# First norm and projection of a transformer in chunks of 512 tokens, its weights rounded during tokenisation, expert-weight peaks taken in later stages

## The chip, the cores and the metric

The kernel runs on one core of a Trainium2 chip. The metric is the device time of one execution in microseconds (us). Engines are named as in the profile: PE is the matrix engine (PEld its weight loads), DVE the vector engine, ACT the scalar engine, POOL the GpSimd engine, SP the queue that issues most transfers. Each engine works through its own list of instructions in order; semaphores tie the lists together.

## The reference

Eight images are cut into 2048 tokens of 192 features (three levels of patches, gathered along a Hilbert curve, each with a linear map, then a fused one). Two layers follow; each adds an attention and a mixture of eight experts to the running state. The change touches the tokenisation and the first attention, whose every tensor is quantised with one scale for the whole tensor:

```python
def fake_quant(x, bits=BITS):
    qmax = float(2 ** (bits - 1) - 1)
    scale = jnp.maximum(jnp.max(jnp.abs(x)), 1e-08) / qmax
    q = jnp.clip(jnp.round(x / scale), -qmax, qmax) * scale
...
h = _L0_tok_ref(x, W0, b0, W1, b1, W2, b2, Wf, bf, idx0, idx1, idx2)
h = h + _L0_attn_ref(_layernorm(h, axis=-1), w_in, w_out)
h = h + _L0_ffn_ref(_layernorm(h, axis=-1), router_w, w1, w2)
...
# inside _L0_attn_ref
wq_in = fake_quant(w_in)
wq_out = fake_quant(w_out)
qkv = jnp.einsum('bsd,ed->bse', x, wq_in)
q = fake_quant(to_heads(q))      # k and v the same
```

A scale per tensor means that nothing may be rounded before the largest magnitude of the whole tensor is known.

## The kernel before

The program is a chain of blocks. Between two blocks all five engines meet at a barrier, so a block lasts as long as its slowest engine. Within a block the order of each engine's work is written out by hand.

**Tokenisation (`tokenise`).** POOL issues 42 indirect gathers, one after another; the last 32 (L256) fetch the finest patches in two halves of 16. DVE reorders each half (the copy at L383), PE transposes and multiplies, ACT empties the accumulators, DVE adds the result to the state `h` and takes statistics (`bn_stats`, L396). Between these, DVE takes the peaks of 16 pieces of the first layer's expert weights, which SP streams through three buffers (`tokw_stage`; `Weigher.weigh`, L127). At the end `offer` (L154) reduces the peaks, POOL spreads the result over the partitions (L160, `partition_all_reduce`) and `scales` (L168 to L171) forms the two scales.

**First norm (`layer_norm`).** DVE forms mean and spread of all 16 tiles of 128 tokens and normalises them (L428), PE transposes them in eight groups (L439), ACT copies the groups to `xnT` (L450). This is a block of its own.

**Projection (first block of `attention0`).** The weights `w_in` and `w_out` are loaded at its start. ACT writes the high half of the tokens in f16 (L562); DVE takes the peak of `xnT` (L588) and of both weights (L590, L591), writes the low half of the tokens (L596), waits for POOL's `partition_all_reduce` (L530) and rounds the weights (L486 to L604). PE then makes 24 groups: 16 of q and k with 512 tokens each (L545), eight of v (L553). ACT empties them (L567, L571), DVE takes their peaks (L610, L615). When all peaks are known, q and k are rounded and stored (`qk_d`), and v is rounded to `vi` (ACT L579, DVE L639).

**Scores, softmax, context.** In the block of the first score pass POOL rounds `xnT` (L688, L691) while DVE reads the score peaks (L704). In the context block DVE also takes the peaks of 16 pieces of the second layer's expert weights (L147).

**Output.** DVE rounds the context (L1075, L1076), PE multiplies by `wout`, ACT copies the product (L1052), DVE forms the batch norm (to L1107), ACT takes one square root in it (L1055) and rounds half of the result (L1057, L1060), PE transposes it back and DVE adds it to `h` (L1117 to L1123). The experts of the first layer follow.

Of the kernel before, what the change touches and what calls it, by code (L numbers as in the profile page):

```python
# [97 lines left out]
class Weigher:  # L98


    def __init__(self, c, a, tag, first, last, ctx, buffers=3, stage=None):
# [4 lines left out]
        self.stage = c.sb(f"{tag}_stage", [P, buffers, 2 * FF], F32, ctx) if stage is None else stage  # L106
        self.staged = [c.sem(f"{tag}_staged{b}") for b in range(buffers)]
        self.weighed, self.peaked, self.reduced = (c.sem(f"{tag}_{n}") for n in ("weighed", "peaked", "reduced"))

    def piece(self, n):  # L110

        m, e = self.pieces[n]
        src = self.a[MATRICES[m]][e]
        rows, width = src.shape
        return self.stage[0:rows, n % 3, 0:width], src, self.c.peaks[0:rows, m, e:e + 1]

    def load(self, sp):
        for n in range(len(self.pieces)):
            if n >= 3:
                sp.wait_ge(self.weighed, n - 2)  # L120
            dst, src, _ = self.piece(n)
            sp.dma_start(dst, src).then_inc(self.staged[n % 3], 16)

    def weigh(self, dve, n):
        src, _, out = self.piece(n)
        dve.wait_ge(self.staged[n % 3], 16 * (n // 3 + 1))
# [47 lines left out]
def tokenise(c, a, scratch, out, st):  # L174
# [5 lines left out]
    with ExitStack() as s:  # L180
# [35 lines left out]
        weigher = Weigher(c, a, "tokw", 0, 2, s)  # L216
# [8 lines left out]
        with nc.Block() as block:  # L225

            @block.sync
            def _(sp):
# [3 lines left out]
                for dst, name in consts:  # L232
                    sp.dma_start(dst, a[name]).then_inc(loaded, 16)
                sp.wait_ge(zeroed, 1)
# [5 lines left out]
                weigher.load(sp)  # L240
# [4 lines left out]
            def _(pool):  # L245
# [12 lines left out]
                weigher.reduce(pool)  # L258
# [94 lines left out]
            def _(dve):  # L353
# [10 lines left out]
                for n in range(2):  # L364
                    weigher.weigh(dve, n)
# [6 lines left out]
                for n in range(2, 5):  # L372
                    weigher.weigh(dve, n)
# [4 lines left out]
                for n in range(5, 10):  # L378
                    weigher.weigh(dve, n)
                left = list(range(10, len(weigher.pieces)))  # L380
                for half in range(2):
                    dve.wait_ge(gathered0[half], 16 * GP)
                    nc.vector.tensor_copy(r0[:, half].rearrange("p b (j f) -> p b j f", j=GP),  # L383
                                          g0[:, half].rearrange("p j (b f) -> p b j f", b=B)).then_inc(ordered, 1)
                    if half == 0:
                        for n in left[0:2]:
                            weigher.weigh(dve, n)
                    for m in range(4):
# [8 lines left out]
                        if half == 0:  # L397
# [6 lines left out]
def layer_norm(c, tag, xnT, xn, st):  # L404

    nc = c.nc
    with ExitStack() as s:
        mv = c.sb(f"{tag}_mv", [P, NT, 2], F32, s)  # L410
        sd = c.sb(f"{tag}_sd", [P, NT], F32, s)
        rs = c.sb(f"{tag}_rs", [P, NT], F32, s)
        pt = c.ps(f"{tag}_pt", [DC, 4, 512], F32, s)
        chain, spread, rooted, normed, turned, kept = (
            c.sem(f"{tag}_{n}") for n in ("chain", "spread", "rooted", "normed", "turned", "kept"))
        with nc.Block() as block:

            @block.vector
            def _(dve):
                steps = Chain(dve, chain)  # L420
                for t in range(NT):
                    last = nc.vector.bn_aggr(mv[:, t, :], st[:, t, :])
                steps.link(last)
                nc.vector.tensor_scalar(rs[:], mv[:, :, 1], EPS, None, ALU.add).then_inc(spread, 1)
                dve.wait_ge(rooted, 1)
                steps.link(nc.vector.reciprocal(rs[:], sd[:]))
# [5 lines left out]
            def _(pe):  # L432
                for g in range(NT // 2):
                    pe.wait_ge(normed, 2 * g + 2)
                    if g >= 4:
                        pe.wait_ge(kept, g - 3)
# [2367 lines left out]
```

## Time and profile before

| what | value |
|---|---|
| median of 3 timed runs | 1155.05 us (1152.61 to 1155.29) |
| profiled execution, its own time | 1150.68 us |
| span of that execution's trace | 1148.9 us |
| PE, DVE, ACT, POOL busy | 758.2, 767.1, 593.1, 337.1 us |
| mean granted PE clock | 0.739 of full |

All times below are read in the trace of the profiled execution, in us from the start of its span. An entry in brackets with an arrow is the idle time of the engine just before the instruction and what ended it; "PEq" with a line there is the meeting of the engines between two blocks.

### The profile page before, as it was taken

How to read it: one execution, taken by the hardware profiler on the slowest of the kernel's cores; microseconds unless marked ns; L12 is line 12 of the kernel's file. 1: busy time of each engine (PE TensorE's matmuls, PEld its weight loads, DVE VectorE, ACT ScalarE, POOL GpSimd, SP SyncE). 2: the span in 40 equal slices, each digit the busy share in tenths (PEclk: the TensorE clock that was granted, in tenths of full speed). 3: DMA queues.
4: the chain of work that ended last, by engine and by line, in shares of the span. 5: the costliest groups of instructions: out<-in, count | busy, mean ns of one | idle time of the engine just before them, and what ended most of it. 6: DMA issues, size and time to landing. Idle time of an engine off the chain costs nothing. (4 is left out here: it accounts for less than half of the span.)

```text
span 1148.9 us, 20594 instructions
## 1 busy us (share of the span) xinstructions
PE 758.2 (66%) x6943; PEld 545.2 (47%) x6944; DVE 767.1 (67%) x1425; ACT 593.1 (52%) x1090; POOL 337.1 (29%) x257
## 2 busy tenths in 40 slices
PE   3746386453488212029999939783776697999994
PEld 2444243221366202018998625331444355788873
DVE  4657798999599788864544336793887885444431
ACT  1233301999677314505555419662884661666652
POOL 6700150000000000024777433464001201477652
PEclk9757655555699655559999959755556699999998
DMA  7700311000342006712443264481000851233331
GB/s 227 241 21 1 76 28 27 15 21 0 133 166 97 1 1 238 260 38 54 59 61 52 37 206 162 151 319 49 2 2 4 302 205 55 36 56 55 52 46 15
DMA packets 57522, 102.43 MB, mean 89 GB/s; under 512 B 9138, under 2 KB 39166, under 8 KB 57450
## 3 DMA queue, kind: packets, MB, share of 16 engines
q1 hardware_dynamic: 41066, 84.93, 21.5%
q0 software_dynamic: 16384, 16.53, 9.5%
q8 instruction: 46, 0.75, 0.3%
q14 instruction: 26, 0.21, 0.1%
HBM read 74.15 MB, written 27.13 MB: 88 GB/s over the span
## 5 line engine op out<-in xcount | busy, mean ns | idle before, releaser
L1697 PE MATMUL m_pu<-m_xgT,m_w 128*128 128x256 f16 (+1 forms) x1380 | 155.8, 263 | 5.4 <-DVE m_xgT L1804 2.9
L1697 PEld LDWEIGHTS m_pu<-m_xgT,m_w 128*128 x1380 | 127.5, 99 | 28.4 <-issue 8.7
L664 PE MATMUL a_pp<-a_room 16*128 16x256 bf16 x384 | 90.0, 412 | 70.9 <-DVE a_v L759 43.1
L1716 PE MATMUL m_py<-m_w,m_hT 128*128 x1404 | 128.9, 248 | 1.0 <-DVE m_yo L1822 0.8
L1716 PEld LDWEIGHTS m_py<-m_w,m_hT 128*128 128x128 f16 x1404 | 111.0, 98 | 10.6 <-issue 2.2
L1804 DVE COPY m_xgT<-m_px 128x768 f16<-128x768 f16 (+1 forms) x46 | 22.9, 497 | 137.4 <-PE m_px L1687 137.4
L1773 ACT ACTIVATE m_pu<-m_pu,m_b,m_unit 128x256 f32<-128x256 f32 (+1 forms) x138 | 64.0, 507 | 73.6 <-PE m_pu L1697 72.2
L664 PEld LDWEIGHTS a_pp<-a_room 16*128 16x128 bf16 x384 | 48.3, 136 | 112.4 <-DVE a_v L759 53.6
L1812 DVE SCALAR_TENSOR_TENSOR m_hT<-m_pu,m_unit,m_hT 128x512 f16<-128x512 f32 (+1 forms) x138 | 85.8, 663 | 19.0 <-ACT m_hT L1766 18.9
L747 ACT ACTIVATE a_ex<-a_v,a_nb 128x256 bf16<-128x256 f16 x192 | 94.3, 492 | 7.3 <-DVE a_nb L771 7.3
L1657 POOL DMA_INDIRECT m_xg<-xn_d,m_token x70 | 69.9, 998 | 40.9 <-PE m_px L1687 21.0
L1766 ACT ACTIVATE m_hT<-m_pu,m_unit 128x512 f16<-128x512 f32 (+1 forms) x138 | 81.3, 632 | 0.0
L1665 POOL DMA_INDIRECT out_h<-m_yo,m_token x39 | 62.1, 1592 | 50.1 <-DVE m_yo L1822 35.9
L1777 ACT ACTIVATE m_pu<-m_pu,m_unit 128x512 f32<-128x512 f32 (+1 forms) x69 | 41.2, 597 | 68.0 <-PE m_pu L1697 67.4
L1665 POOL DMA_INDIRECT h_d<-m_yo,m_token x39 | 62.0, 1591 | 39.3 <-DVE m_yo L1822 27.0
L934 ACT ACTIVATE a_e<-a_pt,a_sc 128x1024 f32<-128x1024 f32 x48 | 51.9, 1114 | 12.6 <-PE a_pt L883 6.6
L759 DVE TENSOR_SCALAR a_v<-a_pp,a_sc 128x2048 f16<-128x2048 f32 x24 | 56.2, 2342 | 2.4 <-PE a_pp L664 2.4
L2044 POOL TENSOR_TENSOR hv_parts<-hv_raw,hv_parts 128x1536 f16<-128x1536 f32 (+1 forms) x16 | 43.6, 2730 | 45.5 <-ACT hv_raw L2039 37.0
L704 DVE TENSOR_REDUCE a_mxs<-a_pp 128x1 f32<-128x2048 f32 x24 | 52.8, 2282 | 1.8 <-PE a_pp L664 1.8
L1227 POOL DMA_INDIRECT m_xg<-xn_d,m_token x8 | 8.1, 1007 | 152.7 <-DVE m_token L1601 150.9
L2592 DVE SCALAR_TENSOR_TENSOR a_hl<-a_e,a_hl 128x1152 f16<-128x1152 f32 x32 | 42.5, 1355 | 11.5 <-ACT a_hl L2570 11.2
L1822 DVE TENSOR_SCALAR m_yo<-m_py,m_share 128x192 f32<-128x192 f32 x78 | 29.6, 413 | 25.5 <-PE m_py L1716 25.4
(397 smaller groups left out, 1656.1 us busy)
## 6 DMA issues: line engine op xcount, KB each, us to landing
tokw_stage<-in_m_w SPq DMA_DIRECT2D x8, 768.0 KB, 6.3
a_room<-in_m_w SPq DMA_DIRECT2D x8, 768.0 KB, 4.5
m_stage<-in_m_w SPq DMA_DIRECT2D x8, 768.0 KB, 4.9
hv_raw<-in_m_w SPq DMA_DIRECT2D x8, 768.0 KB, 6.2
w1h_d<-hv_parts SPq DMA_DIRECT2D x8, 768.0 KB, 4.0
m_w<-w1h_d SPq DMA_DIRECT2D x8, 768.0 KB, 8.8
tokw_stage<-in_m_w SPq DMA_DIRECT2D x8, 576.0 KB, 5.0
a_room<-in_m_w SPq DMA_DIRECT2D x8, 576.0 KB, 3.8
```

The source lines that it names most:

```text
L664: last = nc.tensor.matmul(pp[:, n % 2, j, qt * S:(qt + 1) * S], qkb[:, k % 2, h, qt * P:(qt + 1) * P], qkb[:, k % 2, H + h, :], start=True ...
L704: v.tensor_reduce(mxs[:, n:n + 1], pp[:, n % 2], AX.XY, ALU.max, apply_absolute_value=True).then_inc(read, 1)
L747: last = act.activation(ex[:, n % 2, r], v16t[:, n, r, :], ACT.Exp, bias=nbt[:, n, r:r + 1], scale=scale, accum_out=sumst[:, n, r:r + 1])
L759: v.tensor_scalar(v16t[:, n], pp[:, n % 2].rearrange("p j (t q) -> p (j t) q", q=S), col["f_s"], HALF, ALU.mult, ALU.add).then_inc(read, 1)
L934: act.activation(e[:, j], pt[:, j], ACT.Exp, scale=col["s_s"]).then_inc(raised[j], 1)
L1657: pool.indirect_dma_start(xg[:, m % 2, j, :], None, xn_d, bass.IndirectOffsetOnAxis(ap=token[:, n:n + 1], axis=0)).then_inc(got[m % 2], 16)
L1665: pool.indirect_dma_start(total_d, bass.IndirectOffsetOnAxis(ap=token[:, n:n + 1], axis=0), yo[:, m % 2, j, :], None, compute_op=ALU.add). ...
L1697: last = nc.tensor.matmul(pu[:, u, q // 2, (q % 2) * w:(q % 2 + 1) * w], w1e[:, wpart, tail * FF + q * P:tail * FF + (q + 1) * P], xgT[:, ...
L1716: last = nc.tensor.matmul(py[:, j * D:(j + 1) * D], hT[:, u, hpart, q * w + j * P:q * w + (j + 1) * P], w2e[:, wpart, q * D:(q + 1) * D], ...
L1766: act.activation(hT[:, u, 0, n * 2 * w:(n + 1) * 2 * w], pu[:, u, n, 0:2 * w], ACT.Identity, scale=unit[:, 1:2]).then_inc(hhigh, 1)
L1773: act.activation(pu[:, u, n, q * w:(q + 1) * w], pu[:, u, n, q * w:(q + 1) * w], ACT.Relu, bias=b1[:, bass.ds(e * FC + 2 * n + q, 1)], sca ...
L1812: last = v.scalar_tensor_tensor(hT[:, u, 1, third], pu[:, u, n, 0:2 * w], unit[:, 1:2], hT[:, u, 0, third], ALU.mult, ALU.subtract)
```

## The change

The rounding of `w_in` and `w_out` moves into the tokenisation block (new class `Projection`): SP loads both weights behind the constants, DVE takes their peaks there, POOL spreads these two peaks behind its last gather, and DVE rounds the weights ahead of the copy of the second half of gathers. The norm and the projection become one block. It works in four chunks of 512 tokens; the low half of the tokens is now formed from the transposed tile in PSUM, and peaks of each chunk are taken as it comes. The rounding of v moves to POOL in the score block. The peaks of the first layer's expert weights are taken in the context block (in place of the second layer's), and those of the second layer in the output block, on ACT, as sums of magnitudes.

```diff
 class Weigher:
+    def total(self, act, n):
+        src, _, out = self.piece(n)
+        act.wait_ge(self.staged[n % len(self.places)], 16 * (n // len(self.places) + 1))
+        act.activation(src, src, ACT.Abs, accum_out=out).then_inc(self.weighed, 1)
...
+class Projection:
+    def load(self, sp):
+        sp.dma_start(self.win, self.a["w_in"]).then_inc(self.loaded, 16)
+        sp.dma_start(self.wof, self.a["w_out"]).then_inc(self.loaded, 16)
...
+    def reduce(self, pool):
+        pool.wait_ge(self.peaked, 1)
+        pool.partition_all_reduce(self.peak[:, 0:2], self.top[:, 0:2], P, bass.bass_isa.ReduceOp.absmax)\
+            .then_inc(self.reduced, 1)
+    def whole(self, dve, link):
+        v, col = self.c.nc.vector, self.col
+        dve.wait_ge(self.reduced, 1)
+        link(v.tensor_scalar(self.sc[:, 0:2], self.peak[:, 0:2], 1e-8, 1.0 / QMAX, ALU.max, ALU.mult))
+        link(v.reciprocal(self.sc[:, 2:4], self.sc[:, 0:2]))
+        v.tensor_scalar(self.win, self.win, col["i_w"][0:DC], MAGIC, ALU.mult, ALU.add)
+        link(v.tensor_scalar(self.wof, self.wof, col["i_wo"][0:DC], MAGIC, ALU.mult, ALU.add))
+        v.tensor_scalar(self.wi, self.win, MAGIC, None, ALU.subtract)
+        v.tensor_scalar(self.wout[:], self.wof, MAGIC, None, ALU.subtract).then_inc(self.weighed, 1)
...
 # tokenise, POOL behind the gathers and DVE's last part
-                weigher.reduce(pool)
+                proj.reduce(pool)
...
                 for half in range(2):
+                    if half:
+                        proj.whole(dve, link)
                     dve.wait_ge(gathered0[half], 16 * GP)
...
-                        if half == 0:
-                            weigher.weigh(dve, left[2 + m])
-                weigher.offer(dve)
-                weigher.scales(dve, link)
...
 # attention0, first block, PE
+                    for g in range(4):
+                        turn_rows(g)
+                    for i in range(4):
+                        project(i)
+                        for g in (2 * i + 4, 2 * i + 5):
+                            if g < NT // 2:
+                                turn_rows(g)
...
 # the same block, DVE
+                    norm(0, 4)
+                    x_low(0)
+                    x_low(1)
+                    norm(4, 8)
+                    x_low(2)
+                    x_low(3)
+                    norm(8, NT)
+                    for i in range(4):
+                        x_peak(i)
+                        last = peaks_of(i)
+                        for g in (2 * i + 4, 2 * i + 5):
+                            if g < NT // 2:
+                                x_low(g)
...
 # score block, POOL behind the rounding of xnT
+                        nc.gpsimd.tensor_scalar(vf[:], vf[:], col["f_v"], MAGIC, ALU.mult, ALU.add)\
+                          .then_inc(xrounded, 1)
+                        pool.wait_ge(xrounded, 3)
+                        nc.gpsimd.tensor_scalar(vi[:], vf[:], MAGIC, None, ALU.subtract).then_inc(xrounded, 1)
+                        pool.wait_ge(xrounded, 4)
...
 # output block, SP, then ACT, then DVE's end
+                        weigher.load(sp, 0, 2)
+                        sp.wait_ge(rounded, 1)
+                        weigher.load(sp, 2)
...
+                        for n in range(8):
+                            weigher.total(act, n)
                         act.wait_ge(spread, 1)
                         act.activation(rt[:], rs[:], ACT.Sqrt).then_inc(rooted, 1)
+                        for n in range(8, 11):
+                            weigher.total(act, n)
                         act.wait_ge(inverted, 1)
...
+                        for n in range(11, 16):
+                            weigher.total(act, n)
...
+                        weigher.offer(dve)
+                        weigher.scales(dve, link)
```

On POOL, in the tokenisation block, the rows before are these (an `ISA` row without operands loads the code that the next row needs):

```order
L256 DMA g<-in_p,idx 128x24 x32
L160 ISA
L160 ISA scale<-peak 128x2 [waits tokw_peaked]
L225 UNCONDITIONAL_BRANCH
```

With the change they are these, `a_peak` being the peaks of the two weights:

```order
L311 DMA g<-in_p,idx 128x24 x32
L216 ISA
L216 ISA a_peak<-a_top 128x2 [waits a0i_peaked]
L280 UNCONDITIONAL_BRANCH
```

The place of the two rows is the same; what waits for them is now the rounding of the weights, which on DVE stands in front of the copy of the second half.

On DVE, in the norm and projection, the rows before run like this (norm, barrier, peak of all tokens, low halves, then the peaks of q and k):

```order
L428 TENSOR_SCALAR a_xn<-h,ln_mv,ln_rs 128x192 x15
L416 UNCONDITIONAL_BRANCH
L581 UNCONDITIONAL_BRANCH [waits barrier_Pool_Activation_PE_DVE_SP_release]
L588 TENSOR_REDUCE a_top<-a_xnT 96x1 [waits a0p_chain]
L596 SCALAR_TENSOR_TENSOR a_xs<-a_xnT,a_xs 96x2x512 [waits a0p_xhigh] x4
L602 TENSOR_SCALAR a_wi<-a_win 96x1152 [waits a0p_chain]
L610 TENSOR_REDUCE a_mx<-a_qk 96x1 [waits a0p_kept,a0p_chain]
```

With the change the same engine has this order up to the third chunk (`a_lpt` is the transposed tile in PSUM, `a_ctx` the buffer in which v lies):

```order
L629 TENSOR_SCALAR a_xn<-h,ln_mv,ln_rs 128x192 x3
L634 SCALAR_TENSOR_TENSOR a_xs<-a_lpt,a_xs 96x2x256 [waits a0p_xhigh] x2
L629 TENSOR_SCALAR a_xn<-h,ln_mv,ln_rs 128x192 x4
L634 SCALAR_TENSOR_TENSOR a_xs<-a_lpt,a_xs 96x2x256 [waits a0p_xhigh] x2
L629 TENSOR_SCALAR a_xn<-h,ln_mv,ln_rs 128x192 x8
L641 TENSOR_REDUCE a_mxx<-a_xnT 96x1 [waits a0p_copied]
L649 TENSOR_REDUCE a_mx<-a_qk 96x1 [waits a0p_kept] x4
L654 TENSOR_REDUCE a_mx<-a_ctx 128x1 [waits a0p_kept] x2
L634 SCALAR_TENSOR_TENSOR a_xs<-a_lpt,a_xs 96x2x256 [waits a0p_xhigh] x2
L641 TENSOR_REDUCE a_mxx<-a_xnT 96x1 [waits a0p_copied]
```

The barrier between norm and projection and the rounding of the weights are gone from the list, and the low halves stand between the norms.

On ACT, in the output block, eight pieces now stand ahead of the square root, and the load of its table stands behind them:

```order
L1120 ACTIVATE a_y<-a_py 96x512 [waits a0y_multiplied] x8
L130 ACTIVATE a_room,peaks<-a_room 128x1536 [waits a0n_staged0]
L130 ACTIVATE a_room,peaks<-a_room 128x1152 [waits a0n_staged1]
L130 ACTIVATE a_ctx,peaks<-a_ctx 128x1536 [waits a0n_staged2]
L130 ACTIVATE a_ctx,peaks<-a_ctx 128x1152 [waits a0n_staged3]
...
L1125 ACT_TABLE_LOAD
L1125 ACTIVATE a_rt<-a_rs 96x2 [waits a0y_spread]
```

Before, the table load and the square root followed the eight copies directly.

## Rows read from the trace of the kernel before

**Rows 1.** Windows: length; busy time and count of PE, PEld, DVE, ACT, POOL; clock, DMA share, GB/s.
```profile
82.00:97.00 15.00, 1.67 (x4) 0.85 (x5) 13.52 (x18) 3.91 (x5) 1.29 (x1) 0.56 0.13 39
...
101.00:117.00 16.00, 16.00 (x114) 11.24 (x113) 12.62 (x20) 11.24 (x21) 0.00 (x0) 1.00 0.00 1
692.00:732.00 40.00, 37.65 (x256) 19.41 (x254) 25.03 (x43) 38.47 (x46) 16.43 (x6) 1.00 0.57 207
```

**Rows 2.** Timeline of POOL, tokenisation: start, duration, instruction, idle before.
```profile
55.43 0.94 POOL L256 DMA_INDIRECT g<-in_p,idx  x1 [0.30 <-issue]
67.85 0.37 POOL L160 PARTITION_ALL_REDUCE scale<-peak  x1 [11.48 <-DVE peak L154]
```

**Rows 3.** Timeline of DVE, end of the tokenisation.
```profile
58.66 0.36 DVE L383 COPY r<-g 128x384 f32<-128x384 f32 x1
...
68.87 0.17 DVE L171 RECIPROCAL scale<-unscale 128x2 f32<-128x2 f32 x1
```

**Rows 4.** Timeline of DVE, norm and projection.
```profile
74.31 4.72 DVE L428 TENSOR_SCALAR a_xn<-h,ln_mv,ln_rs 128x192 f32<-128x192 f32 x16
...
82.69 4.42 DVE L588 TENSOR_REDUCE a_top<-a_xnT 96x1 f32<-96x4096 f32 x1
...
93.28 0.16 DVE L486 TENSOR_SCALAR a_sc<-a_peak 128x2 f32<-128x2 f32 x1
...
95.64 0.36 DVE L604 TENSOR_SCALAR a_wout<-a_wof 96x384 bf16<-96x384 f32 x1
...
98.01 0.68 DVE L610 TENSOR_REDUCE a_mx<-a_qk 96x1 f32<-96x512 f32 x1 [1.75 <-ACT a_qk L567]
...
113.34 5.13 DVE L615 TENSOR_REDUCE a_mx<-a_vf 128x1 f32<-128x384 f32 x8
118.51 0.18 DVE L618 TENSOR_REDUCE a_top<-a_mx 128x3 f32<-128x24 f32 x1
...
133.34 0.06 DVE L701 MEMSET a_half<- 128x1 f32 x1 [3.22 <-PEq L510]
```

**Rows 5.** Timeline of PE, projection.
```profile
95.33 16.75 PE L545 MATMUL a_pq<-a_xs,a_wi 96*96 96x512 f16 x64 [13.99 <-DVE a_wi L602]
111.92 5.44 PE L553 MATMUL a_pq<-a_wi,a_xs 96*128 96x192 f16 x64
```

**Rows 6.** Timeline of POOL around changes of its code: score block, second attention.
```profile
141.09 3.66 POOL L688 TENSOR_SCALAR a_xnT<-a_xnT,a_sc 96x4096 f32<-96x4096 f32 x1 [21.91 <-issue]
...
188.48 0.38 POOL L695 PARTITION_ALL_REDUCE a_peak<-a_top  x1 [29.53 <-DVE a_top L707]
...
732.21 0.37 POOL L160 PARTITION_ALL_REDUCE scale<-peak  x1 [5.93 <-DVE peak L154]
```

**Rows 7.** Instructions on `a_xs` by form: shortest, median, longest in ns; first and last start.
```profile
L2319 DVE SCALAR_TENSOR_TENSOR a_xs<-a_pt,a_xs x8: 677/679/687, 690.3 to 714.8; 96x512 f16<-96x512 f32 x8
```

**Rows 8.** Timeline of ACT, norm and projection.
```profile
76.16 0.59 ACT L450 ACTIVATE a_xnT<-ln_pt 96x512 f32<-96x512 f32 x1 [2.17 <-PE ln_pt L439]
...
99.02 0.59 ACT L567 ACTIVATE a_qk<-a_pq 96x512 f32<-96x512 f32 x1 [1.11 <-PE a_pq L545]
```

**Rows 9.** Timeline of ACT, output block, and the first expert-weight pieces behind it.
```profile
391.02 1.28 ACT L1055 ACT_TABLE_LOAD   x1
...
408.75 0.20 ACT L1055 ACTIVATE a_rt<-a_rs 96x2 f32<-96x2 f32 x1 [16.45 <-DVE a_rs L1100]
417.11 2.10 ACT L1057 ACTIVATE a_y<-a_y,a_magics,a_sc 96x2048 f32<-96x2048 f32 x1 [8.15 <-DVE a_sc L1111]
...
440.71 2.76 ACT L1266 ACTIVATE m_w<-m_stage,scale 128x1536 f16<-128x1536 f32 x2 [2.13 <-DMA m_stage<-in_m_w]
```

**Rows 10.** The page's DMA issues: count, KB each, median us from issue to landing.
```profile
tokw_stage<-in_m_w SPq DMA_DIRECT2D x8, 768.0 KB, 6.3
...
m_stage<-in_m_w SPq DMA_DIRECT2D x8, 768.0 KB, 4.9
```

**Rows 11.** Timeline of DVE, last statistics of the output block.
```profile
431.31 0.35 DVE L1123 BATCH_NORM_STATS2 stats<-h 128x6 f32<-128x192 f32 x1
```

More of the change, by code:

```diff
@@ L98, with __init__ @@
 class Weigher:
-    def __init__(self, c, a, tag, first, last, ctx, buffers=3, stage=None):
+    def __init__(self, c, a, tag, first, last, ctx, buffers=3, stage=None, places=None):
         self.c, self.a, self.first, self.last = c, a, first, last
@@ L114, in piece, with load @@
         rows, width = src.shape
[L115 to L120, printed above, removed]
-            dst, src, _ = self.piece(n)
-            sp.dma_start(dst, src).then_inc(self.staged[n % 3], 16)
+        return self.places[n % len(self.places)][0:rows, 0:width], src, self.c.peaks[0:rows, m, e:e + 1]
+    def load(self, sp, first=0, last=None):
+        buffers = len(self.places)
+        for n in range(first, len(self.pieces) if last is None else last):
+            if n >= buffers:
+                sp.wait_ge(self.weighed, n - buffers + 1)
+            dst, src, _ = self.piece(n)
+            sp.dma_start(dst, src).then_inc(self.staged[n % buffers], 16)
+    def total(self, act, n):
+        src, _, out = self.piece(n)
+        act.wait_ge(self.staged[n % len(self.places)], 16 * (n // len(self.places) + 1))
+        act.activation(src, src, ACT.Abs, accum_out=out).then_inc(self.weighed, 1)
     def weigh(self, dve, n):
         src, _, out = self.piece(n)
-        dve.wait_ge(self.staged[n % 3], 16 * (n // 3 + 1))
+        dve.wait_ge(self.staged[n % len(self.places)], 16 * (n // len(self.places) + 1))
         self.c.nc.vector.tensor_reduce(out, src, AX.X, ALU.max, apply_absolute_value=True)\
@@ L371, in _ @@
                                       g2[:].rearrange("p j (b f) -> p b j f", b=B)).then_inc(ordered, 1)
-                for n in range(2, 5):
-                    weigher.weigh(dve, n)
+                proj.peaks(dve, link)
                 dve.wait_ge(summed, 1)
@@ L538, in _ @@
                         if g >= 4:
[L539 to L550 removed]
+                            pe.wait_ge(copied, g - 3)
@@ L559, in _ @@
+                            last.then_inc(multiplied, 1)
+                    for g in range(4):
[5 more added lines that the diff above has]
+                                turn_rows(g)
                 @block.scalar
                 def _(act):
-                    for n in range(4):
-                        act.activation(xs[:, 0, :, n * 512:(n + 1) * 512], xnT[:, :, n * 512:(n + 1) * 512],
-                                       ACT.Copy, scale=XS).then_inc(xhigh, 1)
@@ L564, in _ @@
[L564 to L573 removed]
+                    act.wait_ge(spread, 1)
```

313 lines of the change are left out of this document (162 added, 151 removed).

## The prediction, made before the changed kernel ran

> **What bounds the kernel now.** I read the windows by stage first, then the timelines of the engines in the stages that the change touches. Every block ends at a barrier, so an edit is worth what it does to the engine that ends last in its block.
>
> In the tokenisation POOL's gathers set the pace: the last is issued at 55.43 and takes 0.94, to 56.37 [rows 2]. DVE's copy of that half starts at 58.66 with no wait in front, behind a piece of weights, so its data had come by then [rows 3]. The chain through PE and DVE then runs until offer and scales, which end at 69.04 [rows 3]. From POOL's reduction in them (67.85) that is 1.2, and DVE's step ahead of it about 0.3: 1.5 us for nothing but expert-weight scales [rows 2, 3].
>
> In norm and projection the engines take turns. PE is busy 1.67 of the 15 us from 82 to 97 [rows 1]; it waited 13.99 for the rounded weights and starts at 95.33 [rows 5]. DVE's last peak ends at 118.69 [rows 4]. From 101 to 117 PE is busy all the time at full clock, so PE bounds this second part [rows 1].
>
> **Part 1, the tokenisation's end.** The 16 pieces go, but only the 1.5 of offer and scales was on the path. New on the path is the rounding of the weights in front of the second copy: the same six instructions ran from 93.28 to 96.00, 2.7 us [rows 4]. It waits for POOL's two-column reduction, 0.37 [rows 2], with about 0.1 of handing over, and this waits for the load of its code (the operand-less row in front of it, behind the 32 gathers). Call that load L. Then the copy starts at 56.37 + L + 0.47 + 2.7 = 59.5 + L against 58.66, and the stage shifts by 0.9 + L - 1.5 = L - 0.6. Behind the waiting DVE stand the copy and the last accumulations, and PE and ACT wait for them.
>
> No row shows L by itself. It is bounded by 0 below. Above, the same load had the 11.48 idle us in front of 67.85 [rows 2]; in the second attention it fitted into 5.93 us [rows 6]. The opposite change of code, to elementwise work, is visible: POOL's first rounding starts at 141.09 although the block began at 133.34 [rows 4, 6], 7.8 us. I take L = 5.5, just under the 5.9 of the same load and nearest to the visible 7.8. Part 1 is +4.9, between -0.6 and +10.9.
>
> What the load is, the Trainium skill says (GPSIMD Engine Reference, Terminology): extended instructions live in libraries that are brought into the engine's memory at run time. The visible 7.8 fits that, and no figure is taken from there.
>
> **Part 2, norm and projection.** Up to the first norm nothing changes (DVE at 74.3). Then DVE has 16 norms, 4.7 [rows 4]; eight low halves of 0.68, 5.4, the same form from PSUM elsewhere [rows 7]; four token peaks, together the 4.4 of the whole one; 16 peaks of 0.68, 10.9; eight of 0.64, 5.1 [rows 4]. That is 30.5 us, 104.8 if it never waits. It does wait at the start. ACT got the first tile 1.26 us after its second norm (74.9 to 76.16), and takes 0.59 [rows 8]; so the first low half can start at about 76.9, where the four norms ended at 75.5: 1.4. The second pair of tiles costs 1.3 in the same way, and the second tile of each pair 0.2. That makes 107.9, and with two small reductions 108.2, against 118.69: -10.5.
>
> Does PE or ACT end later? PE starts the first chunk behind the fourth group of transposes, at about 80.9. At the lower clock a group of four matmuls takes 1.7 (0.59 and 1.11 at ACT [rows 8]). At full clock the 64 of q and k come in 13.8 (0.215 each) and the 64 of v in 5.44 [rows 5]; with about 3.2 for four groups of transposes that is 22.4, and the first 4 us at half rate add 2: 105.3. ACT has 40 instructions of 0.6 or less, at most 24 us from 76.2. So DVE ends last, by 2.9. POOL's reduction now has six columns: between 0.4, as the narrow ones [rows 2, 6], and the 1.29 for eight [rows 1], where 0.4 is already in the old path; I add 0.4. Two tiny scale steps leave the front of the rounding, -0.3. Part 2 is -10.4.
>
> **Part 3, what moves into cover.** Rounding v on DVE ended 3.22 us before the next block's first instruction at 133.34 [rows 4], so DVE was not the last engine (the last stores of q and k were under way) and taking 1.75 us off it gives nothing. On POOL, the two roundings of `xnT` lie between 141.09 and 158.95 (188.48 less 29.53), 17.9 us for 8192 elements a lane [rows 6]. The two of v have 6144: 13.4, or 21 if both went at the slower one's rate. They end at 172 to 180, then comes L, then the reduction, for which DVE is ready at 188.3 [rows 6]. At L = 5.5 that is covered; without the cover each us would count in full. The context block has the same pieces in the same sizes from other addresses: 0.
>
> **Part 4, the output block.** ACT takes 16 pieces. A piece of 1536 costs 1.38 (two in 2.76 [rows 9]), one of 1152 about 1.1; the accumulation is taken at nothing, bounded by one more pass, 1.4. The first four pieces are staged early, run from 392.3 to 397.3, and free the buffers one by one. A piece lands 4.9 us after its issue [rows 10], so pieces five to eight end between 400 and 404.5. Before, the table was loaded at 391.02, ahead of 16.45 us of idle; now it comes behind the eighth piece, 1.28 more, 405.8, against the square root at 408.75 [rows 9]. Three pieces fit into the 8.15 idle us in front of 417.11 [rows 9]; the last five run from 421.2 to about 428, before DVE's last statistics end at 431.66 [rows 11]. Only offer and scales are added at the end, +1.5 as above. If nothing covered the pieces, they would cost up to 20.
>
> A rule speaks against this cover. The row shows 1.28 for the load of the table [rows 9]. The Trainium skill (ScalarE: Activation LUTs, What ACT_TABLE_LOAD costs) adds a drain to it, 2.66 us a switch. By the row the square root has 2.9 us to spare, by the page 1.5; the sum is the same by both, but late pieces (a rival below) would cost 1.4 more by the page.
>
> **Sum.** +4.9 - 10.4 + 0 + 1.5 = -4.0 us. The profiled execution took 1150.68 (span 1148.9), so its counterpart would take 1146.7. It lies 4.4 below the median of the timed runs; from 1155.05 I forecast 1151.0, a gain of 0.35%. I count 0.3% (3.5 us) as the least that a measurement tells from no change.
>
> **Rivals.**
>
> *The load of POOL's code is cheap*, L from 0 to 2. For it: nothing excludes 0. Against it: the visible 7.8 the other way round [rows 6]. Part 1 is then about 0, the sum -9: 1146.
>
> *It is dear, 8 to 11 us*, as it is the first load of the program. For it: the row of the first load allows 11.48 [rows 2]. Against it: the same load later fitted into 5.93 [rows 6]. The sum is -1.5 to +1.5: 1155, no change that can be told.
>
> *PE stays at the lower clock through the chunks* (the slower side). In the new order PE pauses between its second and third group of transposes, and at times for ACT's buffers; before, it averaged 0.56 until 97 and stood at 1.00 from 101 on [rows 1], 5.7 us after its start. At 0.43 a matmul q and k take 27.3, v about 10.9, transposes 3.4: from 80.9 to 122.5, with the last peaks 124 against 118.7. The sum becomes +12: 1167. It decides from about 11 us of lower clock beyond the first 4: PE then ends at 110.8 and the total is back at no change. Against it: the second attention's projection, also in chunks, ran 40 us at 1.00 with PE busy 37.65 [rows 1].
>
> *The pieces come late in the output block.* If they land 6.3 us after issue, as in the tokenisation [rows 10], and one by one, the eighth ends near 408 and the square root slips by 0.5 to 2; with a pass of its own for the accumulation by up to 6. The sum is about -1: 1154.
>
> *Nothing is gained, as the projection was covered anyway:* excluded, since PE waited 13.99 us in it for the weights alone [rows 5].
>
> **Chances.** The sum's own case 0.42 (1148 to 1154), cheap load 0.20, dear load 0.20, late pieces 0.08, lower clock 0.10. Faster by over 0.3% (below 1151.6): 0.55, all of the cheap load and most of the own case; within 0.3%: 0.31; slower: 0.14, the clock and the worst of load and pieces together. The range is 1144 to 1159: down to a free load, up to a dear one with an output block that slips or a clock that rises late; about 2 in 10 stay outside.
>
> **What would show each step.** Part 1: POOL's first reduction starts at 62 and DVE's copy at about 65 with the rounding right in front. Part 2: 34 us from the first norm to the reduction of the peaks (74.31 to 118.69 was 44.4), PE's first projection 6.6 us behind the first norm, clock 1.00 from the second chunk on, DVE without a gap after the eighth norm. Part 3: POOL's last rounding well before the score peak. Part 4: ACT idle in front of the square root, the block longer by 1.5. The prediction is wrong if the load is far from 5.5, if PE's clock falls between chunks, or if ACT waits for pieces in front of the square root.

## The result: 1.0% faster, where 0.35% was forecast

In ten runs each, the changed kernel took 1140.18 us (1136.8 to 1144.14) and the kernel before 1151.4 (1148.22 to 1155.29). The ratio is 0.990, with a 95% interval of 0.9885 to 0.9924: 11 us faster. The direction was forecast, the size was not: -4.0 was predicted, and 1140 lies below the range. The forecast time of 1151.0 was counted from 1155.05, the median of three runs; that of ten is 1151.4. So of the 10.8 us between forecast and result 3.6 are the starting point, and the other 7.2 are the change. The profiled executions agree with the medians (span 1137.9 against 1148.9), so the 11.0 us can be looked for block by block.

A block starts on DVE with the first instruction behind the meeting of the engines. The table gives the distances between these starts in the two traces; before, the first two are 72.02 (below) and 133.34 [rows 4], after, 74.45 and 121.80:

| block | before | after | difference | predicted |
|---|---|---|---|---|
| tokenisation, to its end | 72.02 | 74.45 | +2.43 | +4.9 |
| norm and projection | 61.32 | 47.35 | -13.97 | -10.4 |
| scores and softmax | 170.62 | 170.65 | 0 | 0 |
| context | 72.62 | 72.63 | 0 | 0 |
| output | 56.77 | 57.88 | +1.11 | +1.5 |
| all that follows | 715.5 | 714.9 | -0.6 | 0 |

These are blocks of one execution each. In the kernel before, norm and projection ran partly at a lower granted clock than in another execution of the same blocks, by 2.0 us (see the fourth experiment), so of the 13.97 some 12 belong to the change.

**Tokenisation.** The timeline of POOL at its end, after the change: start, duration, instruction, idle time before.

```profile
55.37 0.94 POOL L311 DMA_INDIRECT g<-in_p,idx  x1 [0.30 <-issue]
62.20 0.37 POOL L216 PARTITION_ALL_REDUCE a_peak<-a_top  x1 [5.89 <-issue]
```

And the timeline of DVE from there over the whole norm and projection, after:

```profile
62.61 0.17 DVE L222 TENSOR_SCALAR a_sc<-a_peak 128x2 f32<-128x2 f32 x1 [11.06 <-POOL a_peak L216]
...
65.14 0.36 DVE L434 COPY r<-g 128x384 f32<-128x384 f32 x1
...
73.50 0.62 DVE L444 BATCH_NORM_STATS2 stats<-h 128x6 f32<-128x192 f32 x2
74.45 0.08 DVE L618 MEMSET a_mx<- 128x24 f32 x1 [0.33 <-PEq L280]
...
76.42 1.25 DVE L629 TENSOR_SCALAR a_xn<-h,ln_mv,ln_rs 128x192 f32<-128x192 f32 x4
78.89 0.69 DVE L634 SCALAR_TENSOR_TENSOR a_xs<-a_lpt,a_xs 96x512 f16<-96x512 f32 x1 [1.23 <-ACT a_xs L569]
...
87.72 2.46 DVE L649 TENSOR_REDUCE a_mx<-a_qk 96x1 f32<-96x512 f32 x4
90.09 1.00 DVE L654 TENSOR_REDUCE a_mx<-a_ctx 128x1 f32<-128x384 f32 x2
91.04 1.29 DVE L634 SCALAR_TENSOR_TENSOR a_xs<-a_lpt,a_xs 96x512 f16<-96x512 f32 x2
...
107.24 0.17 DVE L673 TENSOR_REDUCE a_top<-a_mx 128x3 f32<-128x24 f32 x1
...
121.80 0.06 DVE L759 MEMSET a_half<- 128x1 f32 x1 [4.24 <-PEq L498]
```

The load of POOL's code lasts from the end of the last gather (56.31) to 62.20, 5.89 us, and DVE waits for it with the rounding in front of its copy, which starts at 65.14. All this was predicted (62, 65). The end was not: before, DVE stood 2.99 us at the meeting behind its last instruction (the row below, of before); after, 0.33.

```profile
72.02 0.25 DVE L422 BATCH_NORM_AGGREGATE ln_mv<-stats 128x2 f32<-128x6 f32 x2 [2.99 <-PEq L225]
```

**Norm and projection.** From the first norm (76.42) to the reduction of the peaks (107.24) there are 30.8 us; predicted were 34, and before it was 44.2 (74.31 to 118.51) [rows 4]. DVE waits four times, 2.79 us in all, in front of the first four low halves (1.23 at 78.89, and 0.17, 1.22 and 0.17), and then for nothing until its peaks are done. Its groups say how long one step is: four peaks of q and k start at 87.72 and the next instruction at 90.09, 2.37, so 0.59 each; two peaks of v take 0.95. The timeline of PE, after:

```profile
82.80 5.82 PE L540 MATMUL a_pq<-a_xs,a_room 96*96 96x512 f16 x16
...
90.65 3.62 PE L540 MATMUL a_pq<-a_xs,a_room 96*96 96x512 f16 x16
...
104.53 1.48 PE L548 MATMUL a_pq<-a_room,a_xs 96*128 96x192 f16 x16
```

PE starts projecting 6.4 us behind the first norm and ends at 106.0. Its first chunk takes 5.82, the later ones 3.62. From 87 on the clock is 0.99 (windows, after: length, busy time and count of PE, PEld, DVE, ACT, POOL, clock, DMA share, GB/s; the first row answers to the first of [rows 1], where PE was busy 1.67 of the 15 us):

```profile
82.00:97.00 15.00, 15.00 (x89) 10.27 (x88) 14.00 (x27) 11.54 (x22) 0.00 (x0) 0.82 0.01 2
87.00:107.00 20.00, 19.02 (x135) 13.58 (x133) 19.91 (x32) 15.85 (x31) 0.00 (x0) 0.99 0.01 1
```

**Score block.** POOL now rounds v as well (its timeline, after). The last rounding ends at 157.65, and the score peak comes 19.29 us later, so the work is covered:

```profile
146.74 2.82 POOL L747 TENSOR_SCALAR a_ctx<-a_ctx,a_sc 128x3072 f32<-128x3072 f32 x1
149.65 8.00 POOL L750 TENSOR_SCALAR a_vi<-a_ctx 128x3072 bf16<-128x3072 f32 x1
176.94 0.38 POOL L753 PARTITION_ALL_REDUCE a_peak<-a_top  x1 [19.29 <-DVE a_top L765]
```

**Output block.** ACT's timeline after shows the pieces, each with a second instruction that reads the accumulator, and the square root behind 4.09 us of idle time, where it was 16.45 [rows 9]. Its later idle time, 8.15 before, is 4.07 now:

```profile
384.76 1.49 ACT L130 ACTIVATE a_room<-a_room 128x1536 f32<-128x1536 f32 x1 [0.53 <-DMA a_room<-in_m_w]
386.15 0.19 ACT L130 ACTIVATION_READ_ACCUMULATOR a_room<-a_room 128x1 f32 x1
...
391.63 1.28 ACT L1125 ACT_TABLE_LOAD   x1
397.00 0.20 ACT L1125 ACTIVATE a_rt<-a_rs 96x2 f32<-96x2 f32 x1 [4.09 <-DVE a_rs L1174]
```

### The profile page after: what moved, and what is told of

The parts are those of the page before. It is cut to its first block and busy times, and to the rows that moved or that the text cites. A ratio compares the mean times of both kernels' runs of the same rounds, so it can differ in the third digit from the quotient of the medians.

```text
span 1137.9 us, 20601 instructions
## 1 busy us (share of the span) xinstructions
PE 759.3 (67%) x6943; PEld 544.5 (48%) x6944; DVE 740.1 (65%) x1416; ACT 611.7 (54%) x1125; POOL 347.0 (30%) x259
## 5 line engine op out<-in xcount | busy, mean ns | idle before, releaser
L1898 DVE TENSOR_SCALAR m_yo<-m_py,m_share 128x192 f32<-128x192 f32 x78 | 29.6, 413 | 24.5 <-PE m_py L1792 24.4
```

## Theories for the missing 7 us

*The drain.* At the end of a block POOL has a record called DRAIN among those of its sequencer, which the timelines leave out, and comes to the meeting only when it ends. In the tokenisation, the block with the indirect gathers, it ends 3.52 us behind POOL's last instruction; at the end of the projection, which has a reduction but no gathers, 0.07 behind it. Before, POOL's last instruction in the tokenisation was the reduction at the very end, so the 2.99 us were a second cost of the scales, and the move of the reduction to the front of the copy took them away. The records (start and duration; the first and the third at the first meeting, the second at the projection's):

```
before  67.75   3.99  GpSimd DRAIN  (ends 71.74; last reduction ended 68.22)
before 118.73   0.52  GpSimd DRAIN  (ends 119.25; last reduction ended 119.18)
after   45.10  20.99  GpSimd DRAIN  (ends 66.09; last reduction ended 62.57)
```

*The steps.* Instructions on DVE that wait for nothing overlap their predecessor (a peak of q or k lasts 0.68, but starts 0.59 behind the one before), and I had summed durations.

*Rivals.* The 2.99 us were the ordinary price of a meeting, and tokenisation came out short for another reason; and the gain of the projection is all of the early weights, the chunks giving nothing, or the reverse. The prediction's own rival of a cheap load gives a time nearer to the result (1146), but its mechanism is out: the load took 5.89.

## Experiments

The kernels fall into two groups, each timed on one chip with runs of the kernel before: 1151.13 us there for the first four, 1149.36 for the last four. Single executions scatter (the ten of the changed kernel lie between 1136.8 and 1144.1), so blocks of the profiled executions are compared, and the timed medians stand beside them. The ratios are to the kernel before in the same group.

### POOL's last reduction late again

The changed kernel with one more small reduction on POOL, behind the last accumulation:

```diff
                 proj.reduce(pool)
+                pool.wait_ge(added, NT // 2)
+                pool.partition_all_reduce(proj.peak[:, 2:3], proj.top[:, 2:3], P, bass.bass_isa.ReduceOp.absmax)\
+                    .then_inc(proj.reduced, 1)
```

> The changed kernel, with one more partition_all_reduce of one column on POOL at the end of the tokenisation block, behind the last accumulation into h. It writes a column that nobody reads. Theory (POOL's drain): in a block in which POOL has issued gathers, POOL needs about 3.5 us after its last reduction before the engines meet; before the change this lay open (DVE waited 2.99 us), with the change it is covered (0.33 us). Then the extra reduction (0.4 us) brings the wait back: DVE's idle time in front of the next block rises from 0.33 to 3.5 to 4.2 us, the whole kernel is 3.2 to 3.9 us slower than the changed one (1137.9 us of span to about 1141.5). Rival (the 2.99 us belonged to the barrier itself or to PE, whose queue the profile names): the wait rises only by the reduction, to 0.7 to 1.0 us, the span by 0.5.

Measured: 1142.91 us, ratio 0.9925 (0.9899 to 0.9952). Timelines of POOL and then DVE:

```profile
73.45 0.40 POOL L315 PARTITION_ALL_REDUCE a_peak<-a_top  x1 [10.98 <-DVE h L442]
```

```profile
77.69 0.08 DVE L621 MEMSET a_mx<- 128x24 f32 x1 [3.68 <-PEq L280]
```

Nobody uses this reduction's result, and DVE's wait at the meeting grows from 0.33 to 3.68, and the block by 3.24. The drain's record ends at 77.37, 3.52 us behind the reduction. So the drain holds the block, and POOL's last instruction sets when it ends. The timed median lies 2.7 us above that of the changed kernel, but the two intervals overlap; it is the block that decides. That the indirect transfers make the drain long is not shown, as no kernel left them out. In the kernel before it ends 0.05 to 0.23 us behind POOL's last instruction in the blocks in which POOL worked without them, and 1.9 to 8.3 in the later ones with them.

### The kernel before, its scales with the later ones

The kernel before without the first layer's offer, reduction and scales in the tokenisation; they join the second layer's in the context block:

```diff
 # tokenise
-                weigher.reduce(pool)
...
-                weigher.offer(dve)
-                weigher.scales(dve, link)
+                dve.wait_ge(weigher.weighed, len(weigher.pieces))
...
```

> The kernel before, with offer, POOL's reduction and scales of the first layer's expert weights taken out of the tokenisation block and done together with the second layer's at the end of the context block (one reduction of four columns for two of two). Nothing else changes. Theory (drain): the tokenisation ends right behind the last statistics, 1.48 us for the three steps and about 2.7 us of DVE's 2.99 us wait go, together -4.1 us against the kernel before; DVE's wait in front of the norm is 0.3 to 0.5. POOL has then no reduction in this block. Rival (the wait is the barrier's): -1.5 us, the wait stays at 3.

Measured: 1148.76 us, ratio 0.9974 (0.9953 to 0.9995). The timeline of DVE:

```profile
59.84 0.36 DVE L381 COPY r<-g 128x384 f32<-128x384 f32 x1
...
69.11 0.99 DVE L419 BATCH_NORM_AGGREGATE ln_mv<-stats 128x2 f32<-128x6 f32 x11 [0.30 <-PEq L225]
...
128.48 0.06 DVE L698 MEMSET a_half<- 128x1 f32 x1 [3.23 <-PEq L507]
```

The wait falls from 2.99 to 0.30, and the block ends 2.91 earlier, though the copy came 1.18 later in this execution (59.84 against 58.66 [rows 3]); without that it would be 4.1. So those scales had cost about 1.4 in work, close to the 1.5 predicted, and 2.7 in a drain that the prediction did not see. With no reduction in this block the drain's record ends at 60.16, 3.51 behind the last gather (56.65), long before the meeting. The interval of the timed runs holds gains from 0.6 to 5.4 us, and so both the theory's 4.1 and the rival's 1.5; the wait decides between them.

### The rounding behind the last sums

The changed kernel, with the rounding of the weights behind DVE's last statistics instead of in front of the copy:

```diff
                 for half in range(2):
-                    if half:
-                        proj.whole(dve, link)
                     dve.wait_ge(gathered0[half], 16 * GP)
...
                 dve.wait_ge(added, NT // 2)
+                proj.whole(dve, link)
                 dve.wait_ge(proj.weighed, 1)
```

> The changed kernel, with the rounding of w_in and w_out moved on DVE from in front of the copy of the second half of gathers to behind the last accumulation of the tokenisation block. POOL is unchanged. Theory (the 5.9 us in front of POOL's first reduction, plus 2.6 of rounding, are what delays the copy): the copy starts at 57.5 to 58.5 instead of 65.1, the accumulations end at about 67, the rounding behind them at 69.7, and the next block begins at 70 instead of 74.45: -4.0 to -4.6 us against the changed kernel. Rival (the second half's data land later than 58, so that the copy had little to lose): the copy starts at 60 or later and less than 2.5 us is won. Second rival: POOL's drain ends at 66.1 with the reduction at 62.2 in any case and does not limit; if it moves later than 70 the gain shrinks.

Measured: 1135.56 us, ratio 0.9862 (0.9821 to 0.9903). The timeline of DVE:

```profile
57.98 0.37 DVE L432 COPY r<-g 128x384 f32<-128x384 f32 x1 [4.79 <-DMA g<-in_p,idx]
...
69.12 0.35 DVE L227 TENSOR_SCALAR a_wout<-a_room 96x384 bf16<-96x384 f32 x1
70.04 0.08 DVE L617 MEMSET a_mx<- 128x24 f32 x1 [0.56 <-PEq L280]
...
117.23 0.06 DVE L758 MEMSET a_half<- 128x1 f32 x1 [4.26 <-PEq L497]
```

The copy starts 7.2 us earlier, now released by its data; the rounding is still paid (66.88 to 69.47), and the block ends 4.41 earlier. This is what the load of POOL's code cost with DVE's copy queued behind it.

### The early weights alone

The kernel before with its norm block, its order and its whole peak of the tokens, but with the weights loaded and rounded in the tokenisation as after; v is rounded on POOL and the pieces of expert weights are placed as after too. What goes from DVE's list in the projection block of before:

```diff
 # projection block of before, DVE
...
-                    dve.wait_ge(loaded, 32)
-                    v.tensor_reduce(top[0:DC, 0:1], win[:], AX.XY, ALU.max, apply_absolute_value=True)
-                    v.tensor_reduce(top[0:DC, 1:2], wof[:], AX.XY, ALU.max, apply_absolute_value=True)\
-                     .then_inc(peaked, 1)
...
-                    dve.wait_ge(reduced, 1)
-                    scale_of(link, v, peak[:, 0:2], sc[:, 0:2])
...
-                    link(v.tensor_scalar(win[:], win[:], col["i_w"][0:DC], MAGIC, ALU.mult, ALU.add))
-                    v.tensor_scalar(wi[:], win[:], MAGIC, None, ALU.subtract).then_inc(weighed, 1)
...
```

> The changed kernel, but with norm and projection as before the change: the norm a block of its own, then all high halves, one peak of all tokens (4.4 us), all low halves, and the 24 groups in the old order. The weights stay rounded in the tokenisation, v stays on POOL, the expert-weight peaks stay in their new places. It separates the chunks from the earlier rounding. Theory: the wait for the weights goes (peaks of the weights 1.9, rounding 2.7, and POOL's reduction between them), so from the norm's first instruction to the reduction of the peaks it takes 41 to 43 us, against 44.4 before and 31.0 with the chunks; the kernel is 10 to 12 us slower than the changed one, about level with the kernel before. Rival (most of the gain of that stage came from the weights being ready and not from the chunks): 35 us or less and under 5 us slower than the changed one.

Measured: 1145.57 us, ratio 0.994 (0.9902 to 0.9977). Timelines of DVE and then PE:

```profile
74.58 1.17 DVE L467 BATCH_NORM_AGGREGATE ln_mv<-stats 128x2 f32<-128x6 f32 x16 [0.29 <-PEq L280]
...
83.84 0.08 DVE L615 MEMSET a_mx<- 128x24 f32 x1 [2.58 <-PEq L461]
83.86 4.42 DVE L617 TENSOR_REDUCE a_top<-a_xnT 96x1 f32<-96x4096 f32 x1
...
88.20 4.62 DVE L621 SCALAR_TENSOR_TENSOR a_xs<-a_xnT,a_xs 96x1024 f16<-96x1024 f32 x4
...
112.19 0.18 DVE L634 TENSOR_REDUCE a_top<-a_mx 128x3 f32<-128x24 f32 x1
...
126.77 0.06 DVE L721 MEMSET a_half<- 128x1 f32 x1 [4.24 <-PEq L546]
```

```profile
89.46 16.30 PE L576 MATMUL a_pq<-a_xs,a_room 96*96 96x512 f16 x64 [6.96 <-DVE a_xs L621]
```

Norm and projection take 52.19 us (74.58 to 126.77), 9.1 less than before and 4.8 more than after. Not all of the 9.1 comes from the early weights. In the kernel of the second experiment these two blocks stand as before the change, and there they took 59.37 us (69.11 to 128.48) instead of 61.32. The windows of the norm, in the kernel before and then with the scales later (columns as above), show where 1.3 of the 2.0 us come from: PE's 32 transposes took 6.31 at a mean granted clock of 0.63, and 5.08 at 0.75.

```profile
74.31:82.53 8.22, 6.31 (x32) 5.82 (x32) 4.72 (x16) 4.61 (x9) 0.00 (x0) 0.63 0.00 0
```

```profile
71.21:78.36 7.15, 5.08 (x32) 4.71 (x32) 4.73 (x17) 4.32 (x9) 0.00 (x0) 0.75 0.00 0
```

The other 0.7 lies in the projection block, where PE's 64 matmuls of q and k took 16.75 [rows 5] and 16.03. Against that execution the early weights gave 7.2. PE says the same: without the peaks, the reduction and the rounding it starts behind the first low half, 5.62 us into its block (83.84 to 89.46), where it was 12.80 before (82.53, where the first of these windows ends, to 95.33 [rows 5]).

I had expected 41 to 43 us from the first norm to the reduction, and it was 35.7, close to the rival's 35. The timed median lies 5.4 above the changed kernel's, where I had expected 10 to 12 and the rival had under 5. So the bigger part of the gain, 7.2 us, came from taking the weights' work on DVE from the front of PE, and the chunks brought 4.8 on top. The chunks without the early weights were not run; what they would bring alone is open.

### Without three of the four token peaks

This kernel leaves out the token peaks of the second, third and fourth chunk; the scale of the tokens then comes from the first chunk alone, so it computes something else.

```diff
                     for i in range(4):
-                        x_peak(i)
+                        if i == 0:
+                            x_peak(0)
...
```

> The changed kernel without the token peaks of chunks two to four (three reductions of 96x1024; the scale of x then comes from the first chunk alone, so part of the computation is left out). Theory: DVE ends last in the chunks but PE is close behind it (PE ends at 106.0, DVE's last reduction starts at 107.2), so of the 3.4 us that DVE is spared only 1 to 1.5 us come out. Rival (DVE alone is the bound, since low halves and buffers wait for it too): 2.5 us or more.

Measured: 1138.24 us, ratio 0.9906 (0.9875 to 0.9936). The timeline of DVE:

```profile
99.10 2.46 DVE L649 TENSOR_REDUCE a_mx<-a_qk 96x1 f32<-96x512 f32 x4 [1.14 <-ACT a_qk L584]
...
121.34 0.06 DVE L760 MEMSET a_half<- 128x1 f32 x1 [4.25 <-PEq L498]
```

3.6 us of DVE's work are gone, and the block is 0.4 shorter (46.95, from 74.39; I had expected 1 to 1.5). DVE now waits for the accumulators, 1.14 in front of the third chunk's. In the chunks PE and DVE are nearly level, and a lighter DVE alone wins 0.4. The prediction had PE's side end 2.9 us ahead of DVE; in the changed kernel it was 1.2 (106.0 against 107.16). Counted from the first norm, PE's sum was too long by 1.4 (31.0 against 29.6) and DVE's by 2.9.

### No pieces in the output block

The changed kernel without the second layer's pieces in the output block: no loads, no passes on ACT, no offer, reduction and scales. Two small writes set those scales to one. Of the edit, ACT's part:

```diff
-                        for n in range(8):
-                            weigher.total(act, n)
                         act.wait_ge(spread, 1)
                         act.activation(rt[:], rs[:], ACT.Sqrt).then_inc(rooted, 1)
-                        for n in range(8, 11):
-                            weigher.total(act, n)
...
```

> The changed kernel without the 16 pieces of second-layer weights in the output block: no loads, no ACT passes, no reduction and scales (the second layer's two scales are set to one, so part of the computation is left out). Theory: the pieces are wholly covered and only offer, reduction and scales count, so the block gets 1.3 to 1.5 us shorter. Rival (loads and passes beside it slow ACT, DVE or the square root): 2.5 us or more.

Measured: 1140.5 us, ratio 0.9894 (0.9847 to 0.994). The timeline of DVE at the two ends of the block:

```profile
365.42 0.06 DVE L1131 MEMSET a_magics<- 96x1 f32 x1 [0.55 <-PEq L921]
```

```profile
422.14 0.97 DVE L1487 BATCH_NORM_AGGREGATE m_mean<-stats 128x2 f32<-128x6 f32 x13 [1.74 <-PEq L92]
```

56.72 against 57.88 (365.08 to 422.96): the 16 pieces with all that hangs on them cost 1.16. Offer and scales take 1.4 in the changed kernel (419.83 to 421.23), the two writes in their place 0.2. From the start of the block to the end of the last statistics both kernels need 54.8 us, so loads and passes were covered. The timed medians are alike (1140.5 and 1140.18) and can't show 1.2 us.

### v rounded before the meeting again

The changed kernel with v rounded as before the change, by one pass of ACT and one of DVE in the projection block:

```diff
+                    act.activation(vf[:], vf[:], ACT.Identity, bias=magic[:], scale=col["f_v"]).then_inc(lifted, 1)
...
+                    dve.wait_ge(lifted, 5)
+                    link(v.tensor_scalar(vi[:], vf[:], MAGIC, None, ALU.subtract))
...
-                        nc.gpsimd.tensor_scalar(vf[:], vf[:], col["f_v"], MAGIC, ALU.mult, ALU.add)\
-                          .then_inc(xrounded, 1)
-                        pool.wait_ge(xrounded, 3)
-                        nc.gpsimd.tensor_scalar(vi[:], vf[:], MAGIC, None, ALU.subtract).then_inc(xrounded, 1)
-                        pool.wait_ge(xrounded, 4)
```

> The changed kernel, with v rounded as before the change: one ACT pass and one DVE pass in the projection block instead of two POOL passes in the score block. Theory: both places are covered, the next block's start does not move (121.8, within 0.3), and the score block keeps its 55.1 us, since POOL's four passes there end 19 us ahead of the score peak: 0 within 0.3 us. Rival (ACT's 2.9 and DVE's 1.75 reach beyond the stores of q and k): +0.5 to +1.5 us.

Measured: 1137.48 us, ratio 0.9883 (0.9845 to 0.992). The timeline of DVE:

```profile
117.34 1.76 DVE L696 TENSOR_SCALAR a_vi<-a_ctx 128x3072 bf16<-128x3072 f32 x1
121.54 0.06 DVE L757 MEMSET a_half<- 128x1 f32 x1 [2.44 <-PEq L498]
```

1.76 us more on DVE, and its wait falls from 4.24 to 2.44. The block takes 47.18 (74.36 to 121.54) against 47.35, and from there to the division by the softmax sums it takes 161.23 against 160.87. Together that is 0.2 us, too little for one profile to tell from nothing, as the slack of 3.22 [rows 4] had said.

### The rounding in the norm block

The changed kernel with the rounding behind DVE's eighth norm, in front of the third low half; PE waits for the rounded weights ahead of its first chunk:

```diff
                     norm(4, 8)
+                    proj.whole(dve, link)
                     x_low(2)
...
```

> The changed kernel, with the rounding of w_in and w_out moved to the norm's block, behind DVE's eighth norm, where DVE waits 1.22 us for the third tile group. Theory: the copy starts at about 58, the tokenisation ends right behind the accumulations at 67.3 to 67.6, and of the 2.6 us of rounding 1.2 lie in the wait: the peaks' reduction comes 1.4 later within its block. -7.0 + 1.4 = -5.5 us against the changed kernel, a span of about 1132.4, and faster than both kernels. Rival (POOL's drain, 3.5 us behind its reduction at 62.2 plus the meeting, or PE, which starts its first chunk later at the lower clock, holds it): -3.5 us or less.

Measured: 1133.73 us (1132.86 to 1137.27), ratio 0.9861 (0.9821 to 0.9902). The timeline of DVE:

```profile
57.75 0.37 DVE L432 COPY r<-g 128x384 f32<-128x384 f32 x1 [5.71 <-DMA g<-in_p,idx]
...
67.07 0.08 DVE L616 MEMSET a_mx<- 128x24 f32 x1 [0.33 <-PEq L280]
...
74.13 0.16 DVE L222 TENSOR_SCALAR a_sc<-a_peak 128x2 f32<-128x2 f32 x1
...
76.65 1.28 DVE L632 SCALAR_TENSOR_TENSOR a_xs<-a_lpt,a_xs 96x512 f16<-96x512 f32 x2
...
115.42 0.06 DVE L758 MEMSET a_half<- 128x1 f32 x1 [4.16 <-PEq L495]
```

The tokenisation ends 7.38 earlier and the next block grows by 1.0 (48.35). Of the 2.5 us that the six instructions take, 1.22 fill the time in which DVE had waited for ACT ahead of the third low half. The score block starts at 115.42, which is 6.4 earlier than after (I had expected 5.5) and 1.8 earlier than with the rounding behind the last sums (117.23); the two intervals are alike, so between those two the timed runs don't decide. It is faster than the kernel before. Against the changed kernel the block says 6.4 us and the medians 6.4 (1133.73 and 1140.18), but 2.0 of the latter are the difference of the two groups (1149.36 and 1151.4 for the kernel before), only four runs stand on one side, and the intervals of the two ratios overlap (0.9902 and 0.9885 at their ends).

## Why the prediction was wrong

**Part 1, predicted +4.9, measured +2.4.** The estimate of the load held: L = 5.5 against 5.89, and the copy stood at 65.14 where 65 was predicted. It was a choice between wide bounds, 0 and 11. The Trainium skill (GPSIMD Engine Reference, Instruction dispatch) says that the first call of freshly loaded code costs about 6 us without a visible instruction. The trace agrees, with 5.89. What failed is the step that took "1.5 us for nothing but expert-weight scales" as all that goes. I kept the 2.99 us at the meeting, which follow the last of [rows 3], as the same on both sides, although no row showed that they belonged to every meeting. They were POOL's drain behind that same reduction. The two first experiments show it by putting it back (+3.24) and by taking it away (the wait from 2.99 to 0.30).

**Part 2, predicted -10.4, measured -14.0.** The waits were right (2.8 us against 3.1), the order of the steps too. The term that failed is "30.5 us" of DVE's work: it measured 28.0. For q and k and the low halves I had multiplied counts by the duration of one instruction (0.68 [rows 4, 7]), and where nothing is waited for the next one starts sooner than that. Back to back, the 16 peaks of q and k take 0.59 each (9.5 instead of 10.9), the eight of v 4.0 instead of 5.1, the eight low halves 5.0 instead of 5.4; the token peaks came to 4.7 instead of 4.4. For the peaks of v I did divide a group, but 5.13 for eight [rows 4] was not a free run either. The groups of DVE by form, before, from 113 to 119 (busy us, mean ns, idle us in front), show 0.7 us of small waits in it, as DVE followed PE and ACT:

```profile
L615 DVE TENSOR_REDUCE a_mx<-a_vf 128x1 f32<-128x384 f32 x8 | 4.4, 551 | 0.7
```

The Trainium skill (Vector Engine (DVE) Microarchitecture Reference, Measured stream behaviour on trn2) gives 1.0417 ns a column and about 75 ns an instruction in a queue; worked out from it, an estimate is 0.61 for 512 columns and 0.475 for 384. The trace agrees with both within 0.02 (0.59 and 0.47).

The rest of the miss is the reduction with six columns, 0.40 long as before, where I had added 0.4, 0.3 at the waits, and 0.3 at the head of the block, where the aggregates of before had a gap.

I had also not split the part into its two causes. The early weights gave 7.2 and the chunks 4.8; some 2.0 of the 14.0 are the lower clock in the kernel before. And "PE waited 13.99 us in it for the weights alone" was read too widely: PE waited for the tokens in it too, and came 7.2 us sooner when only the weights were early.

**Part 3, predicted 0, measured 0.** The rounding of v on POOL took 10.9 us (146.74 to 157.65), against my estimate of 13.4, and ended 19.29 ahead of the peak. Bringing it back to DVE and ACT changed nothing. The context block took 72.63 against 72.62.

**Part 4, predicted +1.5, measured +1.1.** Mechanism and cover were right. The pieces came sooner than I had them (4.09 us in front of the square root, where 2.9 was predicted), and the last one ended at 416.84, 3.1 ahead of DVE's last statistics. The Trainium skill (ScalarE: Activation LUTs, What ACT_TABLE_LOAD costs) adds a drain to the table load, 2.66 us instead of the row's 1.28; 4.09 us of slack hold both prices, and no run here tells them apart.

**The rest**, 0.6 us behind the output block, is within the scatter of one profile. Together: 2.5 of the drain, 3.6 of the projection, 0.4 and 0.6 are the missing 7. The rival with PE at the lower clock did not come: the first chunk's matmuls of q and k took 5.82, the later ones 3.62 at 0.99. That is 2.2 us lost, where 2 were foreseen.

## What to carry to other kernels

An engine's wait at a meeting belongs to someone: find out which engine comes last, and behind which of its instructions, before calling the wait a constant; here a late instruction on POOL, in a block with indirect gathers, cost its own time and 3.5 us of drain. Work on an engine that will run without waits is summed by the distance from one start to the next, read from a group of back-to-back instructions, not by the duration of one that waited. And something that waits for a load of code should not stand in front of work that doesn't: moving the rounding from in front of the copy into the next block, where DVE had waited, gained 6.4 us by the profiles, on top of the 11 of the whole change.

## What the runs showed beside that

The context block has the same 864 matmuls in every kernel, and pieces of expert weights of the same sizes, and its length was not the same. Its windows in the kernel before, and with the late reduction, and with the rounding behind the sums (columns as above):

```profile
303.96:376.58 72.62, 60.92 (x864) 45.52 (x864) 63.14 (x94) 53.19 (x49) 0.69 (x2) 0.88 0.45 153
```

```profile
295.56:371.43 75.87, 64.84 (x864) 47.79 (x864) 63.38 (x95) 53.56 (x49) 0.69 (x2) 0.84 0.44 147
```

```profile
287.87:359.35 71.48, 59.59 (x864) 44.41 (x864) 63.06 (x94) 53.64 (x49) 0.70 (x2) 0.93 0.45 156
```

864 matmuls took 59.6 to 64.8 us of PE, and the stage 71.5 to 75.9, in the order of the mean granted clock: 0.93, 0.88, 0.84. Where in the stage the clock falls and rises differed from kernel to kernel. What decides it was not tried. It is as large as several terms of this case, so a span from one profile doesn't settle a question of 2 us. The blocks that the edit touches do, unless the clock differs in them too, as in the norm before.
